# Half of the output projection in another bank, f as three fp32r products, level 5 in 32-row products

### Which function is being tuned?

```python
a_logits = (x @ Wfa.T @ Wfb.T).reshape(B, T, H, D)          # "f" in the kernel, per head x(fa).T @ Wfb
g = -jnp.exp(A_log)[None, None, :, None] * jax.nn.softplus(a_logits + dt_bias)
beta = jax.nn.sigmoid(x @ Wb.T)
def step(S, inputs):
    q_t, k_t, v_t, g_t, b_t = inputs
    S = S * jnp.exp(g_t)[..., None]
    kv = jnp.einsum('bhd,bhdv->bhv', k_t, S)
    delta = b_t[..., None] * (v_t - kv)
    S = S + k_t[..., None] * delta[:, :, None, :]
    return (S, jnp.einsum('bhd,bhdv->bhv', q_t, S))
...
out = _rmsn(out, EPS_NORM) * o_norm_w * jax.nn.sigmoid(gate)
return out.reshape(B, T, H * D) @ Wo.T                       # project_out, one head at a time
```

### Which lines change?

1. The first half of the output projection goes to bank 7 (for the last head to bank 7, its second half to bank 6). Its waits for `f_read` and for guests of bank 0 go; the q projection no longer waits for the first half's update; the next head's `chunk_outputs` waits for it instead.
2. f's two factors are split into high and low parts and multiplied as three fp32r products. The split of the parameters covers 896 columns instead of 768, and is made earlier: on ScalarE right behind `turned_og`, on GpSimd right behind `kl_update(i - 1, 0)`. VectorE makes the low part of fa once per sequence.
3. Level 5 is computed as 32-row products of 64 columns, eight per head instead of four of 128 rows and 128 columns, and the copy out of it reads the narrower layout.
4. In the last heads a few operations of GpSimd, VectorE and TensorE that belong to the output of head LAST-2 are moved forward.

```diff
-        faT = [sb(f"faT{b}", [P, SEQ]) for b in range(BATCH)]
+        fahiT = [sb(f"fahiT{b}", [P, SEQ], F32R) for b in range(BATCH)]
+        faloT = [sb(f"faloT{b}", [P, SEQ], F32R) for b in range(BATCH)]
...
         def out_banks(j):
-            return (bank[0], bank[1]) if j < LAST else (bank[6], bank[7])
+            return (bank[7], bank[1]) if j < LAST else (bank[7], bank[6])
...
             def parameters_low(j):
                 pool.wait_ge(s["p_hi"], j + 1)
-                pool.tensor_tensor(wlo[j % 2][:, :], par[j % 2][:, QKV:FB], whi[j % 2][:, :].bitcast(F32), ALU.subtract
+                pool.tensor_tensor(wlo[j % 2][:, :], par[j % 2][:, QKV:GB], whi[j % 2][:, :].bitcast(F32), ALU.subtract
                                    ).then_inc(s["p_lo"], 1)
...
             def step(i):                                   # GpSimd
                 kl_update(i - 1, 0)
+                parameters_low(i + 1)
                 batch_rstd(i - 1)
                 stage_low_weights(i)
                 output_norms(i - 3)
...
                 totals(i, 6)
-                parameters_low(i + 1)
                 softplus_low(i + 1)
...
             kl_update(LAST, 2)
+            output_norms(LAST - 2)
             kl_update(LAST, 3)
             kl_update(LAST, 4)
             kl_update(LAST, 5)
-            output_norms(LAST - 2)
...
             def parameters_high(j):
                 act.wait_ge(par_in[j % 2], 16 * (j // 2 + 1))
                 after(act, s["v_mm"], j - 1)
-                act.activation(whi[j % 2][:, :], par[j % 2][:, QKV:FB], ACT.Copy).then_inc(s["p_hi"], 1)
+                act.activation(whi[j % 2][:, :], par[j % 2][:, QKV:GB], ACT.Copy).then_inc(s["p_hi"], 1)
...
-                act.activation(faT[b][:, :], b_q[:, :], ACT.Copy).then_inc(s["fa_ev"], 1)
+                act.activation(fahiT[b][:, :], b_q[:, :], ACT.Copy).then_inc(s["fa_ev"], 1)
...
-                    src = b_odd[rows, :].rearrange("p (g c) -> p g c", c=HALF)[:, :, at // 2:at // 2 + QUAD]
+                    src = b_odd[rows, 0:2 * SLOT].rearrange("p (g c) -> p g c", c=QUAD)
...
                 turned_og(i - 3)                           # ScalarE
+                parameters_high(i + 1)
                 at_blocks(i - 2)
                 w_evict(i - 2, 0)
                 tap0(i, 0)
-                parameters_high(i + 1)
                 decay(i)
...
+            def fa_low(b):
+                dve.wait_ge(s["fa_ev"], b + 1)
+                dve.tensor_tensor(faloT[b][:, :], b_q[:, :], fahiT[b][:, :].bitcast(F32), ALU.subtract).then_inc(s["fa_lo"], 1)
...
             def project_f(j):
                 if j:
                     pe.wait_ge(s["conv_done"], 3 * (j - 1) + 1)
-                pe.wait_ge(par_in[j % 2], 16 * (j // 2 + 1))
-                pe.wait_ge(s["fa_ev"], j // HEADS + 1)
-                pe.matmul(b_q[:, :], par[j % 2][:, FB:FB + P], faT[j // HEADS][:, :], start=True, stop=True
-                          ).then_inc(s["f_mm"], 1)
+                pe.wait_ge(s["p_lo"], j + 1)
+                pe.wait_ge(s["fa_lo"], j // HEADS + 1)
+                three_products(b_q[:, :], whi[j % 2][:, FB:FB + P], wlo[j % 2][:, FB:FB + P], fahiT[j // HEADS][:, :],
+                               faloT[j // HEADS][:, :], True, True).then_inc(s["f_mm"], 1)
...
                     pe.wait_ge(s["f_read"], j + 1)
-                    if j < 3:
-                        wait_stage(pe, j - 1)
-                    after(pe, s["x2_add"], 2 * (j - 3) + 1)
+                    wait_stage(pe, j - 1)
...
-                size = QUAD if l < LOW else P
-                cols = size // 2
+                size = QUAD if l <= LOW else P
+                cols = QHALF if l < LOW else size if l == LOW else HALF
                 for n in range(NCH):
-                    for at in range(0, P, size):
-                        runs = slice((n * P + at) // (2 * w), (n * P + at + size) // (2 * w))
+                    for at in range(0, P, QUAD if l < LOW else HALF if l == LOW else P):
+                        runs = slice((n * P + at) // (2 * w), (n * P + at + max(size, 2 * w)) // (2 * w))
...
             def chunk_outputs(j, n):
                 if n == 0:
-                    after(pe, s["ogt_ev"], j)
+                    after(pe, s["x2_add"], 2 * j - 1)
...
             def project_out(j, half):
                 pe.wait_ge(s["ogt_ev"], j + 1)
...
-                if j == LAST:
+                if half and j == LAST:
                     pe.wait_ge(s["w_ev"], NCH * NHEAD)
-                elif j == LAST - 1:
-                    pe.wait_ge(s["x2_add"], 2 * (j - 1) + half + 1)
-                elif half == 0:
-                    if j + 3 < NHEAD:
-                        pe.wait_ge(s["f_read"], j + 4)
-                    else:
-                        pe.wait_ge(s["conv_done"], 3 * (j + 2) + 1)
-                    wait_stage(pe, j + 2)
-                else:
+                elif half and j == LAST - 1:
+                    pe.wait_ge(s["x2_add"], 2 * j)
+                elif half:
                     pe.wait_ge(s["sg_done"], j + 3)
```

More of the change, by code:

```diff
@@ L149, in delta_moe @@
         wraw = [sb(f"wraw{p}", [P, FFN_COLS]) for p in range(2)]
-        whi = [sb(f"whi{p}", [P, FFN_COLS], F32R) for p in range(WBUF)]
-        wlo = [sb(f"wlo{p}", [P, FFN_COLS], F32R) for p in range(WBUF)]
+        whi = [sb(f"whi{p}", [P, GB], F32R) for p in range(WBUF)]
+        wlo = [sb(f"wlo{p}", [P, GB], F32R) for p in range(WBUF)]
         xhi = [[sb(f"xhi{p}{t}", [P, SEQ], F32R) for t in range(KT)] for p in range(2)]
@@ L194, in delta_moe @@
         mask_step ident_ok halves_ok masks_raw masks16 consts consts_dve zero_ok id32_ok
-        ln_st ln_mv ln_var ln_rs xn_ok xT_mm xT_ev xT_lo fgb_hi fgb_lo fa_mm ga_mm be_mm fa_ev ga_ev be_ev
+        ln_st ln_mv ln_var ln_rs xn_ok xT_mm xT_ev xT_lo fgb_hi fgb_lo fa_mm ga_mm be_mm fa_ev fa_lo ga_ev be_ev
         be_one beta_ok p_hi p_lo q_mm k_mm v_mm f_mm g_mm tap0 dtap conv_done silu_done fabs f_read e_done
@@ L220, in wait_stage @@
             if NEXT_AT <= i < NEXT_AT + 5:
-                done, value = (("xT_lo", KT + 1), ("xT_lo", 2 * KT), ("fa_ev", 2), ("ga_ev", 2), ("be_ev", 2))[i - NEXT_AT]
+                done, value = (("xT_lo", KT + 1), ("xT_lo", 2 * KT), ("fa_lo", 2), ("ga_ev", 2), ("be_ev", 2))[i - NEXT_AT]
                 eng.wait_ge(s[done], value)
@@ L313, in weights_low @@
                 pool.wait_ge(s["w_hi"], n + 1)
-                pool.tensor_tensor(wlo[n % WBUF][:, :], wraw[n % 2][:, :], whi[n % WBUF][:, :].bitcast(F32), ALU.subtract
+                pool.tensor_tensor(wlo[n % WBUF][:, 0:FFN_COLS], wraw[n % 2][:, :],
+                                   whi[n % WBUF][:, 0:FFN_COLS].bitcast(F32), ALU.subtract
                                    ).then_inc(s["w_lo"], 1)
@@ L703, in weights_high @@
                 after(act, s["d_mm"], 2 * (n - WBUF + 1))
-                act.activation(whi[n % WBUF][:, :], wraw[n % 2][:, :], ACT.Copy).then_inc(s["w_hi"], 1)
+                act.activation(whi[n % WBUF][:, 0:FFN_COLS], wraw[n % 2][:, :], ACT.Copy).then_inc(s["w_hi"], 1)
             def gate_silu(n):
@@ L1179, in stage_low @@
                     turned_x_low(1, i - NEXT_AT)
+                if i == NEXT_AT + 2:
+                    fa_low(1)
                 if i == HEADS - 1:
@@ L1284, in _ @@
             turned_x_low(0, 1)
+            fa_low(0)
             softplus_one(0)
@@ L1352, in _ @@
             low_evict(LAST, 3)
+            output_moments(LAST - 2)
             residual(LAST - 1, 1)
             t_turn(LAST, 2)
+            residual_stream(LAST - 2, 0)
             kq_update(LAST, 4)
@@ L1362, in _ @@
             kq_update(LAST, 5)
-            output_moments(LAST - 2)
             t_turn(LAST, 4)
@@ L1370, in _ @@
             kq_update(LAST, 6)
-            residual_stream(LAST - 2, 0)
             residual(LAST, 1)
@@ L1915, in _ @@
             t_times_x(LAST, 3)
+            project_out(LAST - 2, 0)
             chunk_outputs(LAST - 1, 0)
@@ L1928, in _ @@
             k_times_s(LAST - 1, 3)
-            project_out(LAST - 2, 0)
             l_times_t(LAST, 6)
```

### Where does the old version spend its time?

One profiled execution on the slowest core, in us unless ns is written; L12 is line 12 of the kernel. 1 busy time (PEld: TensorE's weight loads), 2 busy tenths in 40 slices (PEclk: granted clock), 3 DMA queues, 4 the chain that ended last, 5 costly groups with the idle time before them and its releaser, 6 DMA issues.

```text
span 649.0 us, 25701 instructions; the slowest of 8 cores (633.8 to 649.0 us)
## 1 busy us (share of the span) xinstructions
PE 563.3 (87%) x10712; PEld 460.2 (71%) x10712; DVE 468.1 (72%) x1117; ACT 401.1 (62%) x943; POOL 265.8 (41%) x351
## 2 busy tenths in 40 slices
PE   1758889898999998989898989899988989889996
PEld 1646767676777876767776766678776778778885
DVE  4568686868697768786876968677687964686676
ACT  2567476767686757576767575757576655354452
POOL 6243543535354434343444544344253324223441
PEclk9868598979899899889798989897879998889999
DMA  8011010101010101010101010101000001111430
GB/s 232 29 34 35 4 36 2 36 3 36 2 38 3 37 2 37 3 36 3 36 3 37 2 36 3 36 3 36 3 4 2 4 6 49 36 62 54 126 97 33
DMA packets 8882, 20.65 MB, mean 32 GB/s; under 512 B 1088, under 2 KB 4416, under 8 KB 8768
## 3 DMA queue, kind: packets, MB, share of 16 engines
q1 hardware_dynamic: 8768, 19.01, 9.7%
HBM read 17.96 MB, written 1.05 MB: 29 GB/s over the span
## 4 chain that ended last, share of the span: by engine, by line
PE 57%; ACT 15%; DVE 13%; issue 11%; POOL 1%; DMA 1%; POOLq 0%; DVEq 0%; ACTq 0%
PE bank L1598 8%; PE bank L1451 7%; PE bank L1452 6%; PE bank L1453 6%; PE bank L1760 5%; PE bank L1700 4%; DVE kq L963 3%; PE bank L1675 3%; ACT junk L665 2%; PE bank L1731 2%; PE bank L1708 2%; ACT L479 2%; PE bank L1512 2%; PE bank L1716 2%; ACT kqr L555 2%
## 5 line engine op out<-in xcount | busy, mean ns | idle before, releaser
L336 POOL TENSOR_TENSOR kl<-kl,tot 128x256 f32<-128x256 f32 x96 | 65.0, 677 | 155.8 <-PE bank L1598 155.8
L1598 PE MATMUL bank<-kq,kl 128*32 128x32 f32 (+1 forms) x2304 | 82.3, 219 | 12.0 <-DVE kq L963 8.9
L1598 PEld LDWEIGHTS bank<-kq,kl 128*32 128x32 f32 (+1 forms) x2304 | 69.8, 131 | 26.2 <-issue 12.5
L963 DVE TENSOR_TENSOR kq<-kq,tot 128x512 f32<-128x512 f32 x96 | 84.7, 882 | 2.7 <-PE bank L1598 2.7
L1451 PE MATMUL bank<-xhi,whi 128*128 128x512 f32 x168 | 80.7, 480 | 3.1 <-DVE xall L1127 2.1
L1452 PE MATMUL bank<-xlo,whi 128*128 128x512 f32 x168 | 69.0, 411 | 0.0
L1453 PE MATMUL bank<-xhi,wlo 128*128 128x512 f32 x168 | 68.5, 408 | 0.0
L314 POOL TENSOR_TENSOR wlo<-wraw,whi 128x768 fp32r<-128x768 f32 x18 | 34.1, 1899 | 41.4 <-ACT whi L704 41.4
L1451 PEld LDWEIGHTS bank<-xhi,whi 128*128 128x128 f32 x168 | 33.5, 200 | 17.4 <-issue 10.5
L350 POOL TENSOR_TENSOR tot<-a 128x256 f32<-128x256 f32 x16 | 9.8, 613 | 77.2 <-ACT a L543 77.2
L1760 PE MATMUL bank<-wo_sb,ogT 128*128 128x256 f32 x128 | 35.9, 406 | 5.8 <-ACT ogT L672 5.8
(11 more groups left out here) (204 smaller groups left out, 1643.9 us busy)
## 6 DMA issues: line engine op xcount, KB each, us to landing
par<-params_dram SPq DMA_DIRECT2D x16, 519.0 KB, 3.7
wraw<-ffn_dram SPq DMA_DIRECT2D x18, 384.0 KB, 3.1
xall<-x_dram SPq DMA_DIRECT2D x2, 512.0 KB, 7.7
wo_sb<-wo_dram SPq DMA_DIRECT2D x1, 1024.0 KB, 10.6
out_dram<-xall SPq DMA_DIRECT2D x2, 512.0 KB, 2.9
wfa_sb<-wfa_dram SPq DMA_DIRECT2D x1, 128.0 KB, 3.6
wga_sb<-wga_dram SPq DMA_DIRECT2D x1, 128.0 KB, 3.3
wb_sb<-wb_dram SPq DMA_DIRECT2D x1, 8.0 KB, 3.1
```

The lines of the kernel that those rows point to most:

```text
L336: pool.tensor_tensor(halves(kl[:, :], w)[:, :, 0, :], src, totr.broadcast_to([P, SEQ // (2 * w), w]), ALU.mult).then_inc(s["kl_ready"], 1)
L963: dve.tensor_tensor(view, view, totl.unsqueeze(1).broadcast_to([P, 2, m, w]), ALU.mult).then_inc(s["kq_ready"], 1)
L1598: ins = pe.matmul(dst, left[:, n * P + at:n * P + at + size], right[:, :, runs, :], start=True, stop=True)
```

### How long did it take before?

| | before |
|---|---|
| time, median of 3 (lowest to highest) | 653.84 us (652.67 to 662.51) |
| profiled execution: its own time | 650.48 us |
| its span on the slowest core (all cores) | 649.0 us (633.8 to 649.0) |
| mean granted TensorE clock, slowest core | 0.900 |
| busy PE, DVE, ACT, POOL | 563.3, 468.1, 401.1, 265.8 us |
| share of the chain that ended last: PE, ACT, DVE, issue, POOL | 57, 15, 13, 11, 1% |
| level products L1598, form 128x128, x256 | 52.1 us |
| output projection L1760, x128 | 35.9 us |
| f L1512, x32 records | 18.5 us |
| distance between the starts of neighbouring 512-column projection products | 0.23 us |
| ScalarE's cast of a head's 768 parameter columns (L489) | 0.83 us |

### Faster or slower?

The edit cost 6.6% of the run time.

The change made the kernel slower: 697.92 us (median of 4, 695.56 to 705.99) against 654.16 us, a ratio of 1.066 with a 95% interval of 1.053 to 1.079. Medians here are over all executions, and ratios leave out executions in which a die ran longer at a lower clock, so kernels are compared by the ratios; 1% is 6.5 us.

A forecast was written before the change was run, and what follows sets the result against it. Hand-overs from VectorE and ScalarE were taken to pace a nearly always occupied TensorE. A loss of about 2.6 us a head in 12 steps, 31 us, less 9 us, on 654 us gave 676 us, range 657 to 689.

The forecast's parts named there:

- 9 us off: Taken off the 31 us loss for level 5, heads without the collision, the reordered end, and a clock perhaps granted more often.
- VectorE would stand still 2.9 us longer per head, because its update waits for `nrm`.: VectorE's xall update: parameters_low ahead of output_norms on GpSimd delays nrm to 335.9, while that update had started at 332.98.
- The queue behind would not absorb the delay, so 31 us in 12 steps.: After VectorE's wait: about 2.6 us a head lost, 31 us in all; rival: queued work absorbs it, giving 641 us.
- Level 5 in 32-row products would save a little.: TensorE's level 5: 1.16 us falls towards 0.46, about 0.6 a head, mostly not counting because the product behind waits for ScalarE.
- The clock may be granted more often when TensorE rests.: TensorE's granted clock, 0.90 before, might be granted more often with rests; part of the 9 us taken off, no separate size.
- f as three products saves 0.25 us a head; bank 7 gives nothing.: On TensorE, f takes 0.85 instead of 1.10 us; bank 7 frees bank 0 earlier, but the first half already starts with ogT.

### Why the prediction had the direction right and the size wrong

The main cause of the outcome is the order of GpSimd's queue. The step that builds the low part of the next head's parameters stands ahead of the small power operation that gives `nrm`, the scale of the residual update, and it waits itself for a cast that ScalarE does only after evicting the turned output. With that one operation moved behind the norms, all else as in the change, the kernel took 657.25 us instead of 697.92, a ratio of 1.011 to before instead of 1.066. The prediction named this cause. It forecast 676 us because it took 9 us off, in part for things that in fact cost time.

- **VectorE would stand still 2.9 us longer per head, because its update waits for `nrm`.** Right: the wait ahead of the residual update went from 1.16 to 3.96 us, 2.80 more. The trace has the chain as forecast: cast 0.94 us, subtraction 2.09 us, `nrm` 1.01 us, then the update. The Trainium skill, "TensorE: Matmul & The Clock Gate", Architectural detail: the array is 16× 32×32, not 1× 128×128, says that VectorE, ScalarE and GpSimd take their work strictly first in, first out. The trace agrees: `nrm` began at 358.26, right behind the subtraction, although its input was written from 353.88 on for 0.44 us.
- **The queue behind would not absorb the delay, so 31 us in 12 steps.** Right in size. With only the two moves of the split put into the kernel of before, at 768 columns, the time rose by 28 us (by the ratio 4.9%, 32 us), with 40.3 us of VectorE waiting for `nrm`; the change with 896 columns had 44.4 us of it, in 11 waits. TensorE waited for VectorE at level 3 about as long as before (0.72 us against 0.82), so next to nothing was made good there.
- **Level 5 in 32-row products would save a little.** This step failed. The products did get shorter, 0.64 us instead of 1.16 at the full clock. Part of that turned into waiting for ScalarE, as the prediction said it would: a product just behind them waited 0.56 us for `XS` in one period of the change, 0.17 us in one of before.

```profile
348.30 0.44 PE L1675 MATMUL bank<-XS,TC 32*32 32x16 f32 x32 [0.17 <-ACT XS L605]
...
450.49 0.44 PE L1685 MATMUL bank<-XS,TC 32*32 32x16 f32 x32 [0.56 <-ACT XS L608]
```

  But with the shorter products the kernel was slower: 1.011 against 1.001 with the queue in order, and 1.066 against 1.055 in the whole change, about 7 us each time. No single pair of times is clear of its intervals. The clock is the firmer evidence: the mean granted clock was lower by about 0.02 in each of three pairs, in every execution behind the ratios of the one kernel against every one of the other, and the stretch from 16 to 27 us behind the start of the residual update, just after level 5, was at 1.2 GHz for 46 to 49% of its time with the 32-row form and for 27 to 35% with the 128-row form, over seven kernels.
- **The clock may be granted more often when TensorE rests.** This step failed too, and with level 5 it was part of the reason for taking off 9 us; both cost time instead. The granted clock went from 0.91 to 0.87. One part is a fall right behind the pause: in the changed kernel it came behind 82 of 96 pauses; with products filled into the pause behind none, and the kernel was no slower for the added work (1.059 against 1.066). The Trainium skill, "TensorE: Matmul & The Clock Gate", Part 1, says that the slow clock is the default and that activity releases it; by that rule a rest costs clock and gives none back. The filled pause agrees. But a pause is not enough for a fall: with the two moves alone TensorE had longer pauses (33.4 us in sum against 29.6), the clock fell behind 32 of 96, and the mean stayed at 0.913 to 0.916.
- **f as three products saves 0.25 us a head; bank 7 gives nothing.** Not separated. Both together, with the order right and level 5 as before, gave 651.74 us, a ratio of 1.001 (0.996 to 1.006): no saving that can be measured. No run held one of the two alone.

By the ratios, the loss of 6.6% or 43 us is made up in three steps: 32 us for the two moves at 768 columns; 4 us more for f, bank 7 and the 128 further columns; 7 us more for level 5's form. The columns alone would be 3.6 us by an estimate (12 steps at 2.11 less 1.81 us, the mean subtraction in the change and with the moves alone). The steps add up because each is a difference to the one before; each has an interval of about 1% or 6 us to either side, so only the first is clear of noise. The forecast of 676 us fell short by the 9 us that it took off and by the 7 or 8 us that level 5 cost; the 5 us that then remain are less than the interval.

What stays open is why shorter 32-row products at level 5 lower the granted clock behind them, and why the clock falls behind six of seven pauses in the changed kernel and behind one of three where only the split was moved. The order of work differs there: with only the moves, six products of 512 columns of the q projection and three of the k projection stand between the pause and the next small products (353.75 to 356.23 us in one period); in the change the q projection no longer waits for the update, as its bank is free, and runs ahead of the pause, so only the three of the k projection are left there (361.42 to 362.48 us). No run tested whether that is the reason.

### What carries over to other kernels?

When an operation is moved up in an engine's queue, look at what stands behind its new place: here 2.1 us of uncritical work with a wait of its own was put ahead of a 1 us operation on which another engine hung, and the same work put a few short operations later cost at most about 1%. Before counting a saving on TensorE, look at the granted clock of the stretch and of the stretch behind it: products that are shorter can leave the whole slower when the clock falls with them. Take such changes one at a time, since a change of three parts hid one large loss and one small one here.

### What did the runs show of the hardware?

- A pause of 2.24 us on TensorE was followed, between one and two us after work began again, by some 3 us at 1.2 GHz (products of 512 columns 0.43 us apart instead of 0.23). Such a fall came behind 82 of 96 pauses of the changed kernel, and behind none when nine products stood in the pause.
- Adding 108 such products, about 25 us of TensorE's time, to the changed kernel did not make it slower: a ratio of 1.059 (1.044 to 1.074) against 1.066 (1.053 to 1.079).
- Pauses of 2.48 us, longer than the changed kernel's, went with a fall behind only 32 of 96 and with a mean clock of 0.913 to 0.916, against 0.868 to 0.875 in the changed kernel, so pauses alone do not set it.
- The level of 32-row products with 64 columns took 0.64 us at the full clock, against 1.16 us for the 128-row products with 128 columns. With it the mean granted clock was lower by about 0.02 in each of three pairs, and a record of the 128-row level behind it took 378 ns on the mean of eight cores instead of 333.
